# The first weight tiles in quarters and halves, high and low parts waited for apart, nine warm-up products in a graph attention layer

## What was changed

The first two weight tiles are loaded and split in quarters of 256 columns (two blocks k each) and no longer in halves, in the order in which TensorE comes to them, alternating with the blocks of x, over the queues of SyncE and ScalarE. The third tile comes in halves and its load goes ahead of that of `er`. In the first two tiles TensorE no longer waits for the low part of an x block and of a half tile before all products of a block: the high parts are waited for ahead of the high x high products, the low part of x ahead of the second pair, the low part of the weights ahead of the third pair. VectorE empties the first accumulator ahead of splitting the fourth tile. Sixteen warm-up products become nine.

```diff
--- before.py
+++ after.py
@@ -49,7 +49,9 @@
 LEAD = 2
 
 FIRST_TILES = 2
-WARM_UP = 16
+
+QUARTERS = tuple(slice(q * F // 4, (q + 1) * F // 4) for q in range(4))
+WARM_UP = 9
 
 
 HALVES = (slice(0, HALF), slice(HALF, F))
@@ -177,8 +179,10 @@
         x_hi_done, x_lo_done = sem("x_hi_done"), sem("x_lo_done")
         w_hi_done, w_lo_dve, w_lo_pool = sem("w_hi_done"), sem("w_lo_dve"), sem("w_lo_pool")
         q_doubled = sem("q_doubled")
-        first_half_loaded = [sem(f"first_half_loaded{t}") for t in range(FIRST_TILES)]
-        first_half_hi, first_half_lo = sem("first_half_hi"), sem("first_half_lo")
+        quarter_loaded = [[sem(f"quarter_loaded{t}_{q}") for q in range(3)] for t in range(FIRST_TILES)]
+        quarter_hi, quarter_lo = sem("quarter_hi"), sem("quarter_lo")
+        third_half_loaded, third_half_hi, third_half_lo = (
+            sem(n) for n in ("third_half_loaded", "third_half_hi", "third_half_lo"))
         tile_done = sem("tile_done")
         acc_hi, half_hi = sem("acc_hi"), sem("half_hi")
         acc_free = sem("acc_free")
@@ -227,22 +231,29 @@
                 sp.dma_start(keyb[:, slot, :], key_rows[ds(g, 1), :].to_broadcast([P, GE]))\
                   .then_inc(rows_loaded, 16)
 
-            def half_tile(t, h):
-                sp.dma_start(w_raw[:, t, HALVES[h]], weights[t, :, HALVES[h]])\
-                  .then_inc((first_half_loaded, raw_loaded)[h][t], 16)
+            def quarter_tile(t, q):
+                sp.dma_start(w_raw[:, t, QUARTERS[q]], weights[t, :, QUARTERS[q]])\
+                  .then_inc(quarter_loaded[t][q] if q < 3 else raw_loaded[t], 16)
+
+            def third_tile(h):
+                sp.dma_start(w_raw[:, FIRST_TILES, HALVES[h]], weights[FIRST_TILES, :, HALVES[h]])\
+                  .then_inc((third_half_loaded, raw_loaded[FIRST_TILES])[h], 16)
 
             def x_block(k):
                 sp.dma_start(x_raw(k), x_t[:, k, :]).then_inc(x_loaded[k], 16)
 
-            half_tile(0, 0)
+            quarter_tile(0, 0)
             x_block(1)
-            x_block(2)
-            half_tile(0, 1)
-            half_tile(1, 1)
-            for k in range(4, KT):
-                x_block(k)
+            quarter_tile(0, 1)
+            x_block(3)
+            for q in range(2, 4):
+                x_block(2 * q)
+                for t in range(FIRST_TILES):
+                    quarter_tile(t, q)
+                x_block(2 * q + 1)
+            for h in range(2):
+                third_tile(h)
             sp.dma_start(er[:, :, :], edge_rows).then_inc(edges_loaded, 16)
-            first_tile(2)
             sp.dma_start(ec[:, :, :], edge_cols).then_inc(edges_loaded, 16)
             sp.dma_start(ew[:, :], edge_weights.to_broadcast([P, ETYPES])).then_inc(small_loaded, 16)
             sp.dma_start(bcol[:, :], bias_cols).then_inc(small_loaded, 16)
@@ -381,8 +392,9 @@
         @block.scalar
         def _(act):
             act.dma_start(x_raw(0), x_t[:, 0, :]).then_inc(x_loaded[0], 16)
-            act.dma_start(w_raw[:, 1, HALVES[0]], weights[1, :, HALVES[0]]).then_inc(first_half_loaded[1], 16)
-            act.dma_start(x_raw(3), x_t[:, 3, :]).then_inc(x_loaded[3], 16)
+            act.dma_start(w_raw[:, 1, QUARTERS[0]], weights[1, :, QUARTERS[0]]).then_inc(quarter_loaded[1][0], 16)
+            act.dma_start(x_raw(2), x_t[:, 2, :]).then_inc(x_loaded[2], 16)
+            act.dma_start(w_raw[:, 1, QUARTERS[1]], weights[1, :, QUARTERS[1]]).then_inc(quarter_loaded[1][1], 16)
 
 
             act.wait_ge(consts_dve, 1)
@@ -398,27 +410,29 @@
                 act.wait_ge(tile_done, t - RING + 1)
                 high_part(t, s, raws)
 
-            def first_high(t, h):
-
-                act.wait_ge((first_half_loaded, raw_loaded)[h][t], 16)
-                nc.scalar.activation(w_hi[:, t, HALVES[h]], w_raw[:, t, HALVES[h]], ACT.Copy)\
-                    .then_inc((first_half_hi, w_hi_done)[h], 1)
+            def quarter_high(t, q):
+
+                act.wait_ge(quarter_loaded[t][q] if q < 3 else raw_loaded[t], 16)
+                nc.scalar.activation(w_hi[:, t, QUARTERS[q]], w_raw[:, t, QUARTERS[q]], ACT.Copy)\
+                    .then_inc(quarter_hi if q < 3 else w_hi_done, 1)
+
+            def third_high(h):
+
+                act.wait_ge((third_half_loaded, raw_loaded[FIRST_TILES])[h], 16)
+                nc.scalar.activation(w_hi[:, FIRST_TILES, HALVES[h]], w_raw[:, FIRST_TILES, HALVES[h]], ACT.Copy)\
+                    .then_inc((third_half_hi, w_hi_done)[h], 1)
 
             def x_high(k):
 
                 act.wait_ge(x_loaded[k], 16)
                 nc.scalar.activation(x_hi[:, k, :], x_raw(k), ACT.Copy).then_inc(x_hi_done, 1)
 
-            first_high(0, 0)
-            x_high(0)
-            first_high(1, 0)
-            for k in range(1, 4):
-                x_high(k)
-            first_high(0, 1)
-            first_high(1, 1)
-            for k in range(4, KT):
-                x_high(k)
-            high_part(2, 2, 1)
+            for q in range(4):
+                for t in range(FIRST_TILES):
+                    quarter_high(t, q)
+                    x_high(2 * q + t)
+            for h in range(2):
+                third_high(h)
 
 
             act.wait_ge(small_loaded, 32)
@@ -603,12 +617,19 @@
                 nc.vector.tensor_tensor(lo, w_raw[:, s, cols], hi.bitcast(F32), ALU.subtract)\
                     .then_inc(w_lo_dve, 1)
 
-            def first_low(t, h):
-
-                dve.wait_ge((first_half_hi, w_hi_done)[h], t + 1)
-                nc.vector.tensor_tensor(w_lo[:, t, HALVES[h]], w_raw[:, t, HALVES[h]],
-                                        w_hi[:, t, HALVES[h]].bitcast(F32), ALU.subtract)\
-                    .then_inc((first_half_lo, w_lo_dve)[h], 1)
+            def quarter_low(t, q):
+
+                dve.wait_ge(quarter_hi if q < 3 else w_hi_done, FIRST_TILES * (q % 3) + t + 1)
+                nc.vector.tensor_tensor(w_lo[:, t, QUARTERS[q]], w_raw[:, t, QUARTERS[q]],
+                                        w_hi[:, t, QUARTERS[q]].bitcast(F32), ALU.subtract)\
+                    .then_inc(quarter_lo if q < 3 else w_lo_dve, 1)
+
+            def third_low(h):
+
+                dve.wait_ge((third_half_hi, w_hi_done)[h], (1, FIRST_TILES + 1)[h])
+                nc.vector.tensor_tensor(w_lo[:, FIRST_TILES, HALVES[h]], w_raw[:, FIRST_TILES, HALVES[h]],
+                                        w_hi[:, FIRST_TILES, HALVES[h]].bitcast(F32), ALU.subtract)\
+                    .then_inc((third_half_lo, w_lo_dve)[h], 1)
 
             def x_low(k):
 
@@ -616,15 +637,12 @@
                 nc.vector.tensor_tensor(x_lo[:, k, :], x_raw(k), x_hi[:, k, :].bitcast(F32),
                                         ALU.subtract).then_inc(x_lo_done, 1)
 
-            first_low(0, 0)
-            x_low(0)
-            first_low(1, 0)
-            for k in range(1, 4):
-                x_low(k)
-            first_low(0, 1)
-            first_low(1, 1)
-            for k in range(4, KT):
-                x_low(k)
+            for q in range(4):
+                for t in range(FIRST_TILES):
+                    quarter_low(t, q)
+                    x_low(2 * q + t)
+            for h in range(2):
+                third_low(h)
 
 
             dve.wait_ge(edges_loaded, 32)
@@ -702,9 +720,9 @@
                     count_later(g, slot, range(2 * s + 1, 2 * s + 2))
                 choose_cells(g)
 
-            for t in range(FIRST_TILES):
-                low_part(t + LEAD, t + LEAD)
-                evacuate(t, t)
+            evacuate(0, 0)
+            low_part(FIRST_TILES + 1, FIRST_TILES + 1)
+            evacuate(1, 1)
             low_part(FIRST_TILES + LEAD, 0)
             evacuate(FIRST_TILES, FIRST_TILES)
             value_table()
@@ -908,26 +926,42 @@
             for i in range(WARM_UP):
                 pe.matmul(acc[0][:, 0:P], zeros[:, :], zeros[:, :], start=True, stop=True)
 
+            def quarter_ready(done, whole, t, q):
+
+                pe.wait_ge(done if q < 3 else whole, FIRST_TILES * (q % 3) + t + 1)
+
             for k in range(KT):
+                cols = slice(k * P, (k + 1) * P)
+                pe.wait_ge(x_hi_done, k + 1)
+                for t in range(FIRST_TILES):
+                    if k % 2 == 0:
+                        quarter_ready(quarter_hi, w_hi_done, t, k // 2)
+                    pe.matmul(layer_acc[t][:, 0:N], w_hi[:, t, cols], x_hi[:, k, :], start=(k == 0), stop=False)
                 pe.wait_ge(x_lo_done, k + 1)
                 for t in range(FIRST_TILES):
-                    if k == 0:
-                        pe.wait_ge(first_half_lo, t + 1)
-                    if k == KT // 2:
-                        tile_ready(t)
-                    ins = by_outputs(layer_acc[t][:, 0:N], t, k, x_hi[:, k, :], x_lo[:, k, :])
+                    pe.matmul(layer_acc[t][:, 0:N], w_hi[:, t, cols], x_lo[:, k, :], start=False, stop=False)
+                for t in range(FIRST_TILES):
```

(11 more changed lines are left out.)

## What the kernel has to compute

```python
q = x @ wq.T + bq
k = x @ wk.T + bk
v = x @ wv.T + bv
q2 = (q @ wiq.T + biq).reshape(N, H, D).transpose(1, 0, 2)     # H = 16 heads, D = 64
k2 = (k @ wik.T + bik).reshape(N, H, D).transpose(1, 0, 2)
v2 = (v @ wiv.T + biv).reshape(N, H, D).transpose(1, 0, 2)
scores = einsum('hnd,hmd->hnm', q2, k2) / 8 + mask              # mask built from the edge list
out = einsum('hnm,hmd->hnd', softmax(scores), v2)
x = layernorm(x + out.reshape(N, 1024) @ wo.T + bo)
```

## The kernel as it stood

| what | before |
|---|---|
| median of 3 runs | 297.7 us (297.44 to 297.91) |
| the profiled execution's own time | 297.57 us |
| its span, first to last instruction | 295.8 us |
| TensorE busy | 289.2 us, 98% of the span |
| chain of waits: TensorE's share | 96% |
| granted TensorE clock, mean | 0.995 |
| warm-up (L909) | 1.14 to 7.12 us |
| first block of x split: high part, low part | done at 6.08, at 6.86 us |
| first real product (L891) | 7.12 us |
| first product of the third tile | 15.59 us |
| one product of 128 x 384 (L891 to L893) | 334 ns, one begins every 0.17 us |
| high part of a half tile, of a tile, of an x block | 0.63, 1.05, 0.52 us |
| low part of a half tile, of a tile, of an x block (VectorE) | 0.69, 1.23, 0.55 us |

### One profiled run, no edit

One profiled execution on the slowest core, in us unless ns is written; L12 is line 12 of the kernel. 1 busy time (PEld: TensorE's weight loads), 2 busy tenths in 40 slices (PEclk: granted clock), 3 DMA queues, 4 the chain that ended last, 5 costly groups with the idle time before them and its releaser, 6 DMA issues.

```text
span 295.8 us, 5260 instructions
## 1 busy us (share of the span) xinstructions
PE 289.2 (98%) x1640; PEld 274.3 (93%) x1640; DVE 200.8 (68%) x494; ACT 175.9 (59%) x331; POOL 141.3 (48%) x124
## 2 busy tenths in 40 slices
PE   8999999999999999999999999999999999999992
PEld 8999999999999998888999999999999998888882
DVE  4879977667766774204468798888888888833184
ACT  4863234433443352421298999999999999934432
POOL 2000635545555552659955354636372727845600
PEclk9999999999999999999999999999999999999998
DMA  7979556443662438826211303121222222410013
GB/s 220 377 237 334 190 190 191 139 156 131 213 214 91 131 135 334 306 73 196 97 38 63 115 16 129 48 94 54 88 70 71 71 71 71 161 55 0 2 71 142
DMA packets 14318, 39.83 MB, mean 135 GB/s; under 512 B 3200, under 2 KB 4832, under 8 KB 14176
## 3 DMA queue, kind: packets, MB, share of 16 engines
q1 hardware_dynamic: 12192, 38.38, 37.6%
q0 software_dynamic: 1680, 0.62, 1.1%
q10 hardware_dynamic: 432, 0.66, 0.8%
HBM read 37.44 MB, written 2.21 MB: 134 GB/s over the span
## 4 chain that ended last, share of the span: by engine, by line
PE 96%; DVE 1%; ACT 1%; issue 0%
PE bank L900 21%; PE bank L891 19%; PE bank L893 19%; PE bank L892 19%; PE bank L998 6%; PE bank L981 5%; PE bank L967 3%; PE bank L971 3%; PE bank L909 2%; DVE h_lo L793 0%; ACT h_hi L499 0%; ACT res L576 0%; ACT h_hi L394 0%; DVE att_sum L767 0%; DVE stats L865 0%
## 5 line engine op out<-in xcount | busy, mean ns | idle before, releaser
L337 POOL DMA_INDIRECT mask_cells<-cell_value,cell x48 | 53.6, 1117 | 75.1 <-DMA mask_cells<-cell_value,cell 31.3
L308 POOL TENSOR_TENSOR w_lo<-w_raw,w_hi 128x1024 fp32r<-128x1024 f32 x20 | 47.6, 2405 | 42.9 <-DVE probs L786 38.8
L891 PE MATMUL bank<-x_hi,w_hi 128*128 128x384 f32 x192 | 64.3, 335 | 0.0
L893 PE MATMUL bank<-x_hi,w_lo 128*128 128x384 f32 x192 | 64.1, 334 | 0.0
L892 PE MATMUL bank<-x_lo,w_hi 128*128 128x384 f32 x192 | 64.1, 334 | 0.0
L394 ACT ACTIVATE w_hi<-w_raw 128x1024 fp32r<-128x1024 f32 x50 | 52.4, 1054 | 19.3 <-PE bank L900 13.6
L440 ACT ACTIVATE h_hi<-bank,bcol 128x384 f32 (+1 forms) x24 | 14.0, 581 | 57.0 <-PE bank L893 57.0
L891 PE MATMUL bank<-h_hi,w_hi 128*128 128x384 f32 x128 | 46.4, 362 | 0.0
L603 DVE TENSOR_TENSOR w_lo<-w_raw,w_hi 128x1024 fp32r<-128x1024 f32 x30 | 36.6, 1223 | 12.5 <-ACT w_hi L394 10.2
L893 PE MATMUL bank<-h_hi,w_lo 128*128 128x384 f32 x128 | 43.0, 336 | 0.0
L892 PE MATMUL bank<-h_lo,w_hi 128*128 128x384 f32 x128 | 42.9, 335 | 0.0
(11 more groups left out here) (104 smaller groups left out, 530.6 us busy)
## 6 DMA issues: line engine op xcount, KB each, us to landing
w_raw<-weights SPq DMA_DIRECT2D x54, 512.0 KB
probs<-key_rows SPq DMA_DIRECT2D x6, 512.0 KB
res<-x_rows SPq DMA_DIRECT2D x1, 1536.0 KB, 6.7
out<-res SPq DMA_DIRECT2D x6, 256.0 KB, 2.0
v<-x_t SPq DMA_DIRECT2D x6, 192.0 KB, 5.7
w_raw<-weights SPq DMA_DIRECT2D x3, 256.0 KB, 4.2
mask_cells<-cell_value,cell POOLq DMA_INDIRECT x48
mask_cells<-mask SPq DMA_DIRECT2D x1, 576.0 KB, 4.4
```

The source lines that it names most:

```text
L308: nc.gpsimd.tensor_tensor(lo, w_raw[:, s, cols], hi.bitcast(F32), ALU.subtract)\
L337: nc.gpsimd.indirect_dma_start(out=mask_cells, out_offset=bass.IndirectOffsetOnAxis(ap=cell[:, c:c + 1], axis=0), in_=cell_value[:, c:c + ...
L891: pe.matmul(out_ps, w_hi[:, s, cols], moving_hi, start=(k == 0), stop=False)
L893: return pe.matmul(out_ps, w_lo[:, s, cols], moving_hi, start=False, stop=(k == KT - 1))
```

## On the chip

The kernel needs nearly the same time, 0.30% less.

The changed kernel takes 296.73 us, the median of 7 runs (296.62 to 297.43), against 297.77 us for the kernel before (297.44 to 298.04, 7 runs): a ratio of 0.9970, 95% interval 0.9960 to 0.9979. That is 1.04 us less.

The account below looks back on a forecast made before the run. TensorE was taken to bound the kernel, waiting for nothing after its first product. A start 2.0 us earlier, less about 0.3 us of waits and 0.4 to 0.5 us at half speed, nets 1.3 us: 296.4 us, range 295.5 to 297.7.

Parts of the forecast that it names:

- TensorE alone sets the length: Whole program: from the first product on TensorE waits for nothing, so what the head gives reaches the end.
- The first real product: Head: with nine warm-up products done at 5.0 us, it starts near 5.1 instead of 7.12, 2.0 us earlier.
- What is given back: Head: about 0.3 us of first-block waits for the second tile's quarter, plus 0.4 to 0.5 us from half-speed products.
- Half-speed products: Head: products before 6.3 us run at half speed, costing 0.4 to 0.5 us.
- The last x block and the fourth tile's low part: x block converted about 0.6 us after 11.03, asked for at 13; low part done at 18.15, needed at 18.3: just enough.
- The way to the other side: Gaps delay the clock's rise some three us, losing 1.6 us: about 298.0 or 298.5 us; chance of slower 0.10.

## Looking back

### Why the prediction was right, and where its terms were off

The main cause of the measured 1.04 us: with the first operands split finer, TensorE can go on to real products as soon as its warm-up is over, and works on without long waits for the second tile. With twelve warm-up products in both, the changed kernel took 296.92 us and the old one 297.81; in the profiled executions the changed one began its second block of products at 7.21 us, where the old one first touched the second tile at 8.52. Fewer warm-up products alone gave nothing: the old kernel with nine was slower (ratio 1.0024), with twelve the same (0.9999). The finer split alone, with the old sixteen, gave 0.66 us (297.13 against 297.79), the larger part. Going from sixteen to nine in the changed kernel gave the rest by medians, 0.4 us, but the intervals of the two ratios to the kernel before, 0.9971 to 0.9992 and 0.9960 to 0.9979, overlap, so that this part is not shown.

In the profiled executions all of the effect lies ahead of the third tile, since in eight of nine the time was the third tile's start plus 281.9 to 282.1 us. What the finer split consists of was narrowed, not settled: with the loads put back to halves the kernel kept the gain (0.9965, twelve warm-up products), and so did another with the joint waits put back (0.9968). Common to both are the conversions in quarters, the order of the products, high times high of both tiles first, the third tile in halves and ahead of `er`, and the first accumulator emptied ahead of the fourth tile's split; these were not tried apart. The third tile's halves may count: whole, its low part ended at 14.99 us in the kernel before, and three variants of the changed kernel began that tile between 14.53 and 14.88.

**That TensorE alone sets the length, so that a gain in the head reaches the end: right, with one hidden exception.** The list that the prediction went by holds the waits of the products; the weight loads waited at three more lines of the kernel, for 0.3 to 0.5 us each, but these are alike in all nine profiles and cost the change nothing. In the profiled execution of the changed kernel TensorE's weight load waited 0.48 us for GpSimd at 139.15, and the product behind it came 0.25 us later than in its neighbours, measured from the third tile. GpSimd's scatter of the edges ended 3.7 us later than in the kernel before (mask read back at 136.33 against 132.62). In seven other profiles of this study that read began between 129.90 and 134.12, early enough. The page before showed no wait there because a wait that is not taken leaves no line; the slack, 3.7 us between the low part's end near 135.9 and TensorE's weight load at 139.57, could have been read.

**The first real product, predicted near 5.1 us in place of 7.12: right in time, worth less than put.** It came at 4.99, right behind 18 warm-up instructions at 0.21 us each. The quarter's conversion, put at 4.1 for its landing, began at 4.11, but that was luck: ScalarE was busy with its own four issues and a table load until then, and with one transfer fewer to issue it began at 3.65. And the early start was not what paid: with twelve warm-up products the first real one came at 6.08, and the kernel took 296.92 us, the same within the intervals.

**What is given back, predicted at 0.7 to 0.8 us: too small, the failed step.** The profiled execution gave back 1.74 us in the head: 0.66 in the first block, where I had put 0.3, and 1.08 in the third, where I had put none. Both were waits for the second tile's quarters. I had followed the first quarters and the last x block to their landing and had no term for the second tile's second quarter, the fourth transfer of ScalarE's queue, which was converted only at 8.51 us, and between 7.81 and 8.24 in three other profiles. Over the first 8 us the five kernels with quarter loads moved 205 to 229 GB/s in the mean, the four with half loads 228 to 235. With that quarter loaded earlier its hole was gone, one of 1.34 us stood at the quarter before it, and the time was 0.26 us lower, which is not clear of noise. By medians the kernel gave back less than in that profile: if the start came 2.13 us earlier in the other executions too, which no profile shows, 1.04 kept leaves about 1.1, an estimate.

**Half-speed products, predicted to cost 0.4 to 0.5 us: nearly nothing.** Only the first real product was slow (0.63 us long, against 0.33 later), and TensorE would have waited for the second tile anyway. The pace had doubled by 5.98. That this cost fell away made up for part of the hole that was not foreseen, so that the forecast of 296.4 us came within 0.33 us of the measured 296.73 partly by luck.

**The last x block and the fourth tile's low part, predicted to be just in time: no wait came of either, but not for the reasons given.** The last x block was converted at 12.16 us, 1.13 later than before and not 0.6, ahead of its use at 14.14. The chain to the fourth tile, which was to move forward a little, moved back by 1.03 us, to 17.95: ScalarE was through with the third tile 0.66 us later, at 14.19, and then waited 0.34 us for the small loads, so that the softplus began at 14.53 and not 13.53. The low part ended at 19.18, and TensorE's weight load for the fourth tile came at 19.22, with no slack left. Had the third tile begun 1.3 us earlier than before, as predicted, and not 0.41, TensorE would have come for it about 0.9 us too early, an estimate from these figures. The smaller gain hid this.

**The way to the other side, a clock that stays low because of gaps: real, but not in this kernel.** The changed kernel's gaps left TensorE busy for 0.92, 1.00, 1.00 and 0.08 of the us from 5 to 9, and the granted clock read 1.00. The old kernel with nine warm-up products, busy for 0.34, 0.38 and 0.41 of the three us from 5 to 8, fell to a granted 0.50, 1.2 GHz, from 9 to 12 us, and its third tile began at 17.57 us. In the changed kernel, with the same nine, no profile shows such a fall.

That the 16 warm-up products end at 7.1 was itself one execution's number. In one of the changed kernel with sixteen they ended at 6.10, as the doubling came near 4 us and not near 6. The Trainium skill, TensorE: Matmul & The Clock Gate, in "What's actually happening", says that the number of slow products at the start differs from run to run of the same kernel. The traces agree: with TensorE busy from 1.13 us on, three profiles show the doubling between 5.8 and 6.2 us, two near 4, and one, of the old kernel with twelve, not before 7, its first real product still 0.65 us long at 6.80.

### What to carry to other kernels

Shortening a warm-up pays only if real products can fill its place. So split the first operands finer before you shorten it: the finer split gave most of the gain here, the shorter warm-up without it gave nothing (0.9999 with twelve products) or cost 0.9 us (with nine), in one profile with a fall of the clock. When operands arrive at the pace of the loads, an earlier first product is not an earlier end; follow each operand of the first blocks to its landing, for a hole that a reordered load closes can open at another one. And before counting a gain to the end, read how much slack the side engines have at the points where the main engine meets them, as a wait that was just not taken leaves no line in the profile.

### What the runs showed of the hardware

- The granted clock reads 1.00 from the start while the warm-up runs at 0.21 us an instruction and later at 0.11, half the time. Only the fall in the middle of the program shows in that column, as 0.50. At the start the pace of the instructions has to be read instead.
- The moment at which the pace doubles moved between about 4 and 7 us over executions of nearly the same head, with TensorE busy from 1.13 us on in all of them, but for a wait of 0.18 us ahead of the product at 6.80 in the latest. The execution with sixteen warm-up products in which it came early was the fastest of that kernel's ten (296.54 to 297.81 us).
- With quarters, rows of 1 KB, the rate from 4 to 5 us was 163 to 222 GB/s in five profiles, and 254 to 297 in the four with halves, rows of 2 KB. Why was not tried.
- GpSimd's scatter of 48 indirect transfers, which no edit touched, began between 30.5 and 33.1 us and was read back between 129.9 and 136.3 us. Counted from its own start it took 99 to 105 us.
